# f32 products instead of split f16 products in a four-layer attention and mixture kernel

**Trace summary.** The page is one execution under the profiler, slowest core; times in us unless marked ns, Lnnn a source line. Parts: engine busy times, 40 slices in busy tenths (PEclk is TensorE's granted clock), DMA queues, the critical chain, the costliest instruction groups (busy, mean ns, idle before and its releaser), DMA issues.

```text
span 554.1 us, 9140 instructions
## 1 busy us (share of the span) xinstructions
PE 381.2 (69%) x3252; PEld 263.4 (48%) x3252; DVE 350.1 (63%) x886; ACT 197.2 (36%) x397; POOL 236.5 (43%) x215
## 2 busy tenths in 40 slices
PE   1465988969997886104999999920066585585687
PEld 1344656756675665102666666620023452453555
DVE  5986678757676653864333333307869779769753
ACT  4013434434455354300333333310026245245252
POOL 4959869497765232254697221037042040010000
PEclk9979899999999898656999999975569789798799
DMA  6686473664633000510343122011001000000000
GB/s 225 208 262 226 140 234 127 212 192 152 211 108 120 2 21 20 171 39 17 97 144 100 56 63 60 31 57 55 21 1 38 0 20 1 1 20 1 1 20 20
DMA packets 39675, 48.40 MB, mean 87 GB/s; under 512 B 3056, under 2 KB 31600, under 8 KB 39632
## 3 DMA queue, kind: packets, MB, share of 16 engines
q1 hardware_dynamic: 37760, 42.70, 24.2%
q0 software_dynamic: 1872, 5.11, 3.5%
HBM read 34.31 MB, written 13.50 MB: 86 GB/s over the span
## 4 chain that ended last, share of the span: by engine, by line
PE 40%; DVE 31%; POOL 11%; DMA 6%; issue 5%; ACT 4%; SPq 1%; DVEq 0%; POOLq 0%
POOL we L549 4%; PE dve_b L1432 3%; DMA stage<-in_weights 3%; DVE we L1352 3%; DVE we L1300 3%; DVE nmx L949 2%; PE act_b L1432 2%; POOL we L546 2%; POOL stage L547 2%; DVE work L931 2%; DMA stack_rows<-misc 2%; PE turn_b L1707 2%; PE act_b L1718 2%; PE act_b L1720 2%; PE act_b L1719 2%
## 5 line engine op out<-in xcount | busy, mean ns | idle before, releaser
L949 DVE TENSOR_REDUCE nmx<-dve_b 128x2 bf16<-128x512 f32 (+1 forms) x96 | 59.9, 679 | 4.8 <-PE dve_b L1462 4.5
L1461 PE MATMUL dve_b<-region 128*128 128x128 f16 (+1 forms) x256 | 41.1, 270 | 25.9 <-DVE nmx L949 14.8
L707 ACT ACTIVATE probs<-act_b 128x512 f32<-128x512 f32 x96 | 50.5, 604 | 22.9 <-PE act_b L1491 22.9
L652 POOL TENSOR_TENSOR krstd<-kvar,const 128x2 f32<-128x2 f32 x8 | 5.6, 705 | 117.9 <-DVE kvar L1313 103.3
L549 POOL TENSOR_TENSOR we<-stage,we 128x1024 f16<-128x1024 f32 x24 | 51.0, 2127 | 2.0
L629 POOL DMA_INDIRECT vcols<-token_rows,index x23 | 23.4, 1017 | 53.7 <-PE turn_b L1684 30.2
L1218 DVE TENSOR_TENSOR probs<-turn_b,probs 128x512 f16<-128x512 f32 x23 | 15.9, 691 | 36.0 <-ACT probs L813 36.0
L1461 PEld LDWEIGHTS dve_b<-region 128*128 128x128 f16 x256 | 21.0, 104 | 36.8 <-DVE nmx L949 20.4
L1487 PE MATMUL act_b<-region 128*128 128x256 f16 (+1 forms) x128 | 37.6, 334 | 0.4 <-ACT probs L707 0.4
L1489 PE MATMUL act_b<-nmR,pick 128*128 128x256 bf16 (+1 forms) x256 | 37.8, 250 | 0.0
L546 POOL TENSOR_SCALAR we<-stage 128x1024 f16<-128x1024 f32 x24 | 26.0, 1081 | 22.6 <-DMA stage<-in_weights 22.6
(11 more groups left out here) (245 smaller groups left out, 1119.3 us busy)
## 6 DMA issues: line engine op xcount, KB each, us to landing
stage<-in_weights SPq DMA_DIRECT2D x24, 512.0 KB, 5.0
stage<-in_weights SPq DMA_DIRECT2D x11, 384.0 KB, 3.6
stack_rows<-misc SPq DMA_DIRECT2D x8, 512.0 KB, 3.2
stack_rows<-misc SPq DMA_DIRECT2D x16, 256.0 KB, 3.7
region<-stack_rows SPq DMA_DIRECT2D x16, 256.0 KB, 2.8
region<-stack_rows SPq DMA_DIRECT2D x32, 128.0 KB, 3.2
expert_rows<-probs SPq DMA_DIRECT2D x23, 128.0 KB, 1.9
xres<-in_x SPq DMA_DIRECT2D x4, 256.0 KB, 7.4
```

The lines of the kernel that those rows point to most:

```text
L707: act.activation(probs[:, k % 6, :], act_b(name)[:], ACT.Exp, scale=SCORE_DOWN).then_inc(act_used.sem, 1)
L949: dve.tensor_reduce(nmx[h][:, t, h0:h0 + nh], dve_b(name)[:].rearrange("p (h n) -> p h n", h=nh), X, ALU.max, negate=True).then_inc(dve_us ...
L1461: pe.matmul(bank[:, i, :], qbd_[:, hp, ab, t * P:(t + 1) * P], kst_[:, hp, 0:keys], start=(i == 0), stop=False, skip_group_check=True)
```

**Starting point.**

| | before |
|---|---|
| time, median of 3 | 554.22 us |
| the profiled execution | 555.89 us, its span 554.1 us |
| mean granted clock of PE | 0.877 of full |
| PE busy | 381.2 us (69%), 3252 matmuls |
| DVE busy | 350.1 us (63%) |
| POOL busy | 236.5 us (43%) |
| ACT busy | 197.2 us (36%) |
| DMA | 48.40 MB |

**Reference program.**

```python
x = x + mha(layernorm(x), ctx, ctx)                      # causal
h = layernorm(x)
x = x + block(h, Wq, Wk, Wv, Wo, w_ln1, w_ln2, Wr, Wg, Wu, Wd)
#   block: h + mha(rmsnorm(h) @ Wq.T, ..) @ Wo.T, then
#   + top 2 of 8 experts of width 512 (silu(x Wg.T) * (x Wu.T)) Wd.T
x = x + wkv(w, u, layernorm(x), ctx)                     # a scan over tokens
x = x + mixture(layernorm(x), gate_w, w1, w2, w3, ws1, ws2, ws3)
#   mixture: top 2 of 8 experts of width 128, and a shared one
```

**Change tried.** Weights are loaded as f32 straight to where they are used: no staging, no split on POOL. Every product is one f32 matmul per chunk of the contraction. Turned activations are written once, as f32, by ACT for attention rows, hidden rows of the last mixture and its input (these banks move from the ring turn_b to act_b), and by DVE for the expert blocks. The scales that the f16 halves needed are gone. POOL multiplies Wq, Wk, Wv with the norm's weight once, in place. Each block's offset is loaded into its register one block ahead rather than all 23 before the first block. The scores of attention keep their f16 pairs.

```diff
-            def split(u):
-                kind, c, n = UNITS[u]
-                high, low = (w[:, c:c + n] for w in w_at[kind])
-                s = stage[u % STAGES][:, 0:n]
-                pool.wait_ge(staged[u % STAGES], 16 * (u // STAGES + 1))
-                step(pool.tensor_scalar(high, s, W_UP, 0.0, ALU.mult, ALU.add))
-                step(pool.tensor_scalar(s, s, W_UP, 0.0, ALU.mult, ALU.add))
-                wait_step()
-                pool.tensor_tensor(low, s, high, ALU.subtract).then_inc(w_ready, 1)
...
-            def lower_rows(w):
-                pool.wait_ge(rows_high.sem, rows_high.at(w))
-                pool.tensor_tensor(rows[:, :, DIM:2 * DIM], att_of(w), rows[:, :, 0:DIM], ALU.subtract).then_inc(rows_low.sem, 1)
...
+            pool.wait_ge(a_loaded, 16)
+            for c in range(DC):
+                ins = pool.tensor_scalar(wa[:, c * 3 * DIM:(c + 1) * 3 * DIM], wa[:, c * 3 * DIM:(c + 1) * 3 * DIM], col(COL_LN1 + c), 0.0, ALU.mult, ALU.add)
+            ins.then_inc(a_ready, 1)
...
+            def load_experts(n):
+                nonlocal part
+                for _ in range(n):
+                    sp.dma_start(we[:, part * E0:(part + 1) * E0], w_d[:, A_COLS + part * E0:A_COLS + (part + 1) * E0]).then_inc(e_loaded, 16)
+                    part += 1
...
+            def turned(name, dst):
+                act.wait_ge(act_filled.sem, act_filled.at(name))
+                act.activation(dst, act_b(name)[:].rearrange("p (c n) -> p c n", c=DC), ACT.Copy).then_inc(act_used.sem, 1)
...
-            def hidden_low(k):
-                dve.wait_ge(hid_high.sem, hid_high.at(k))
-                dve.tensor_tensor(hM[k % 2][:, 1, :], turn_b(f"H{k}")[:], hM[k % 2][:, 0, :], ALU.subtract).then_inc(turn_used.sem, 1)
...
-            def hidden_halves(b, t, c):
...
-                dve.tensor_tensor(m16[:, t, 1, e0:e0 + n, :], turn_b(name)[:, 0:n * P].rearrange("p (e n) -> p e n", e=n),
-                                  m16[:, t, 0, e0:e0 + n, :], ALU.subtract).then_inc(turn_used.sem, 1)
...
-            def split_product(out, terms, low_low=False):
-                mm = [(l, r) for lhs, rhs in terms for l, r in ([(lhs[0], rhs[0]), (lhs[0], rhs[1]), (lhs[1], rhs[0])] + [(lhs[1], rhs[1])] * low_low)]
-                for i, (l, r) in enumerate(mm):
-                    ins = pe.matmul(out, l, r, start=(i == 0), stop=(i == len(mm) - 1))
+            def product(out, terms):
+                for i, (l, r) in enumerate(terms):
+                    ins = pe.matmul(out, l, r, start=(i == 0), stop=(i == len(terms) - 1))
                 return ins
...
-                x = xgT[k % 2]
-                for c in range(DC):
-                    high_w, low_w = (we[s][:, off + c * INTER:][:, bass.ds(reg, INTER)] for s in range(2))
-                    pe.matmul(bank(name)[:], x[:, 0, c, :], high_w, start=(c == 0), stop=False)
-                    pe.matmul(bank(name)[:], x[:, 1, c, :], high_w, start=False, stop=False)
-                    ins = pe.matmul(bank(name)[:], x[:, 0, c, :], low_w, start=False, stop=(c == DC - 1))
-                ins.then_inc(bank.filled.sem, 1)
+                product(bank(name)[:], [(xgT[k % 2][:, c, :], we[:, off + c * INTER:][:, bass.ds(reg, INTER)]) for c in range(DC)]).then_inc(bank.filled.sem, 1)
...
-            regs = [pe.value_load(offset[0:1, k:k + 1], min_val=0, max_val=(EXPERTS - 1) * 3 * E0) for k in range(BLOCKS)]
+            regs = {0: weights_of_block(0)}
             for k in range(2):
                 turn_block(k)
             for k in range(BLOCKS + 1):
...
                 if k < BLOCKS:
                     gate_up(act_b, f"G{k}", k, 0, regs[k])
                     gate_up(dve_b, f"U{k}", k, E0, regs[k])
+                    if k + 1 < BLOCKS:
+                        regs[k + 1] = weights_of_block(k + 1)
```

More of the change, by code:

```diff
@@ L47 @@
 B_COLS = W2 + NE1 * DIM
[L50 to L55, removed]
+E_PARTS = {-1: 2, **{s: 3 for s in range(7)}, 7: 1}
+B_PARTS = 9
+B_FIRST = A_COLS + E_COLS
 W_COLS = A_COLS + E_COLS + B_COLS
-STAGES = 3
 INST = 2 * BATCH
@@ L62 @@
 LAST = INST - 1
-UNITS_OF = {-1: 1, **{s: 4 for s in range(5)}, 5: 3, 6: 2, 7: 1}
 NTOK = BATCH * TOK
@@ L152, in ring_events @@
     w = LAST - 1
-    turn += [f"hT{w}", f"ot{LAST}0", f"ot{LAST}1", f"hT{LAST}", "X0", "X1"]
-    act += [f"p{LAST}.{k}" for k in range(6)] + [f"o{LAST}0"] + [f"p{LAST}.{k}" for k in range(6, 12)] + [f"o{LAST}1", f"x2{w}", f"x2{LAST}"]
+    turn += [f"ot{LAST}0", f"ot{LAST}1", "X0", "X1"]
+    act += [f"p{LAST}.{k}" for k in range(3)] + [f"hT{w}"] + [f"p{LAST}.{k}" for k in range(3, 6)] + [f"o{LAST}0"]
+    act += [f"p{LAST}.{k}" for k in range(6, 12)] + [f"o{LAST}1", f"hT{LAST}", f"x2{w}", f"x2{LAST}"]
     dve += [f"rk{w - 1}", f"wo{w}0", f"wo{w}1", f"ix{w - 1}", f"wo{LAST}0", f"wo{LAST}1", f"lg{w}", f"rk{w}", f"lg{LAST}", f"ix{w}", f"rk{LAST}", f"ix{LAST}"]
@@ L170, in ring_events @@
         if c:
-            act += [f"mg{old}{t}{i}" for t in range(TT) for i in range(3)]
-            turn += [f"m{old}00", f"m{old}01"]
+            act += [f"{a}{old}{i}" for a, i in (("mg", "00"), ("mg", "01"), ("mg", "02"), ("mg", "10"), ("m", "00"), ("m", "01"), ("mg", "11"),
+                                                ("m", "02"), ("mg", "12"), ("m", "10"), ("m", "11"), ("m", "12"))]
             dve += [f"gl{old}", f"mu{old}00", f"mu{old}01", f"mu{old}02", f"mu{old}10", f"mu{old}11"]
@@ L177, in ring_events @@
         if c:
-            turn += [f"m{old}{n}" for n in ("02", "10", "11", "12")]
             dve.append(f"mu{old}12")
         if new < BATCH:
-            turn.append(f"x4{new}")
+            act.append(f"x4{new}")
             dve.append(f"yT{new}1")
@@ L188, in high_events @@
 def high_events():
[L190 to L199, removed]
+    return [f"{a}{p}" for p in range(INST) for a in (("k", "q") if p < BATCH else ("pq", "pk"))]
 def kernel_body(nc, x_d, ctx_d, ctxT_d, w_d, c_d, out_d):
@@ L211, in kernel_body @@
         stack_d = nc.dram_tensor("stack_rows", (2, 2, P, 4, 2 * TOK), F16, kind="Internal").ap()
-        rows_d = nc.dram_tensor("token_rows", (NTOK, 2 * DIM), F16, kind="Internal").ap()
+        rows_d = nc.dram_tensor("token_rows", (NTOK, DIM), F32, kind="Internal").ap()
         y_d = nc.dram_tensor("expert_rows", (BLOCKS * P, DIM), F32, kind="Internal").ap()
-        wa = [sb(f"wa{s}", [P, A_COLS], F16) for s in range(2)]
-        we = [sb(f"we{s}", [P, E_COLS], F16) for s in range(2)]
+        wa = sb("wa", [P, A_COLS])
+        we = sb("we", [P, E_COLS])
         region = sb("region", [P, 2 * B_COLS], F16)
-        wb = [region[:, s * B_COLS:(s + 1) * B_COLS] for s in range(2)]
-        w_at = {"a": wa, "e": we, "b": wb}
-        stage = [sb(f"stage{s}", [P, E0]) for s in range(STAGES)]
+        wb = region[:].bitcast(F32)
+        w_gate = wa[:, A_GW:A_GW + DC * EXPERTS]
         const = sb("const", [P, C_COLS])
         identb = sb("identb", [P, P], BF16)
-        identh = sb("identh", [P, P], F16)
         mask_id = sb("mask_id", [P, P], BF16)
@@ L250, in kernel_body @@
         vT = [misc[:, 512 * b:512 * (b + 1)].rearrange("p (c n) -> p c n", c=DC) for b in range(BATCH)]
-        x0T = sb("x0T", [P, 2, DC, TOK], F16)
-        rows = sb("rows", [P, TT, 2 * DIM], F16)
+        x0T = sb("x0T", [P, DC, TOK])[:]
+        rows = sb("rows", [P, TT, DIM])
         nmx = [sb(f"nmx{h}", [P, TT, P], BF16) for h in range(2)]
@@ L317, in kernel_body @@
         sgM = [pf[:, 512 * i:512 * (i + 1)] for i in range(2)]
-        hM = [pf[:, 1024 + 512 * i:1024 + 512 * (i + 1)].bitcast(F16).rearrange("p (s n) -> p s n", s=2) for i in range(2)]
+        hM = [pf[:, 1024 + 512 * i:1024 + 512 * (i + 1)] for i in range(2)]
         yM = [pf[:, 2048 + DIM * i:2048 + DIM * (i + 1)] for i in range(2)]
         vf = vcols[:].rearrange("p a t n -> p (a t n)")
-        xg = [vf[:, DIM * i:DIM * (i + 1)].bitcast(F16) for i in range(3)]
-        xgT = [vf[:, 768 + DIM * i:768 + DIM * (i + 1)].bitcast(F16).rearrange("p (s c n) -> p s c n", s=2, c=DC) for i in range(2)]
-        wf = [we[i][:].bitcast(F32) for i in range(2)]
+        xg = [vf[:, DIM * i:DIM * (i + 1)] for i in range(3)]
+        xgT = [vf[:, 768 + DIM * i:768 + DIM * (i + 1)].rearrange("p (c n) -> p c n", c=DC) for i in range(2)]
+        wf = [we[:, i * (E_COLS // 2):(i + 1) * (E_COLS // 2)] for i in range(2)]
         class Back:
@@ L382, in kernel_body @@
         cleared = sem("cleared")
-        staged = [sem(f"staged{s}") for s in range(STAGES)]
-        w_ready = sem("w_ready")
+        a_loaded = sem("a_loaded")
+        a_ready = sem("a_ready")
+        e_loaded = sem("e_loaded")
         context_ready = signal("context_ready", batches)
@@ L407, in kernel_body @@
         gathered = [sem(f"gathered{i}") for i in range(3)]
-        hid_high = signal("hid_high", range(BLOCKS))
         y_stored = [sem(f"y_stored{i}") for i in range(2)]
         v_loaded = sem("v_loaded")
+        b_loaded = sem("b_loaded")
```

(135 more changed lines are left out.)

202 lines of the change are left out of this document (57 added, 145 removed).

**Forecast.** It took a pipeline of eight attention instances (PE and POOL busy), then 23 expert blocks limited by PE alone, as setting the end. Sum: 28 - 8 + 2 - 9 - 4 + 4 = +13 us, so 567 us, range 553 to 578.

**After the run.** Slower: a run takes 1.6% more time than it did.

| | before | after |
|---|---|---|
| time, median of 4 | 554.56 us (553.28 to 556.2) | 563.5 us (561.96 to 564.24) |
| ratio to before | 1 | 1.0156, 95% interval 1.0121 to 1.0191 |
| profiled execution, its span | 555.89, 554.1 us | 561.96, 560.0 us |
| PE busy | 381.2 us (69%) | 434.4 us (78%) |
| DVE busy | 350.1 us (63%) | 310.1 us (55%) |

A forecast was written before the change was run, and what follows sets the result against it.

The forecast's parts named there:

- The price of f32, read from matmuls that were f32 before: Expert blocks: an f32 matmul of 512 columns takes 0.85 us against 0.65 us for three f16; 23 blocks cost 28 us.
- Register loads: Ahead of the expert blocks, one load left of 23: minus 8 us; the other 22, between matmuls: plus 2 us.
- Attention: First half: taking out POOL's splits saves perhaps 15 us, PE's longer projections take 6 back: minus 9 us.
- The router's end: The router's tail loses the high and low row halves, twice: minus 4 us.
- The last mixture: Last stage: DVE drops about 3.5 us a batch, PE gains 5.8 us, partly on the path: plus 4 us.
- The way to the other side: First half, held by POOL and weight stages far more, gives 30 us back; end near 548 us; chance of faster 0.11.

**Why the prediction was right, and where its terms were off.**

The forecast was slower by 13 us, at 567 us with a range of 553 to 578; it came out slower by 8.9 us, at 563.5 us. Direction, range and main cause came true. That the loss would pass 2%, for which it gave 0.81, did not: it was 1.56%. The main cause of the measured outcome is that TensorE, the only limit of the 23 expert blocks, does an f32 matmul in more time than the three f16 matmuls that it replaces: a block went from 4.56 to 5.82 us and the stage from 109.8 to 138.6 us. With the blocks' products alone put back to three 16-bit passes, the changed kernel took 539.2 us in place of 563.5 us.

- *The price of f32, read from matmuls that were f32 before.* The prediction took two records for an f32 matmul and 0.11 us for a record of 128 columns, and got 0.85 us for 512 columns against 0.65 us for three f16 ones, 28 us for the stage. Measured: 1.72 us for two such matmuls, 0.86 us each, and +28.8 us. Right. One step in it was assumed: the 0.11 us came from f32 transposes, which leave one record each, and was taken for a record of a product; it held. The Trainium skill's page "FP8 and Floating Point Precision", section "TensorE Precision Notes", says that true FP32 takes four passes through the array. By that rule it would be 4/3 of three passes; the trace agrees for 512 columns, at 0.86 to 0.65 us.
- *Register loads.* 23 loads in a row ahead of the first block were put at 8 us, and 2 us of cost between the blocks. The stretch from the last table of tokens to the first product fell from 20.3 to 11.1 us, 9.2 us, and with this part alone made in the kernel before it fell to 11.3 us (the kernel took 548.8 against 555.35 us). Between the blocks the loads cost nothing, neither in the changed kernel nor there.
- *Attention.* This is the term that was mis-sized: 15 us from POOL, of which longer projections would take 6 back, so -9 us. It measured -16.9 us. The 6 us were about right: a set of queries, keys and values went from 3.93 to 5.18 us of PE and an output projection from 1.48 to 1.82 us, 6.4 us in four sets. Chain of waits before (start us, us, what; output projection first):

```profile
155.15 1.48 PE dve_b L1432 x12
...
157.65 1.31 PE act_b L1432 x12
158.96 2.62 PE turn_b L1432 x24
```

  and after:

```profile
138.78 1.82 PE dve_b L1308 x8
141.62 1.73 PE act_b L1308 x8
143.35 3.45 PE turn_b L1308 x16
```

  So, if all of that lay on the path, the gain ahead of it was near 23 us and not 15. The kernel before with its 24 expert units split by one POOL operation instead of three took 539.5 us (555.35 beside it), attention ending 18.4 us sooner. In the kernel before POOL splits from 127.26 to 140.39 us without a pause and only then computes the root of the eighth instance. The prediction read POOL's 24.44 us busy of 30 and named the delayed roots, but gave the 15 us without a working; the delay of the roots added up from slot to slot (with less splitting the root came 7 us sooner at the fourth instance, 14 us at the sixth, 20 us at the eighth) and had to be followed along the chain. That chain was there to be read: from 60 us to the end of attention, splits add up to 30 us in it and loads into staging buffers to 10 us.
- *The router's end.* Two fewer steps for high and low row halves, twice: 4 us forecast, 4.5 us measured.
- *The last mixture.* 4 us forecast, 7.7 us measured. The forecast let PE's extra 5.8 us a batch (4.9 us by busy time, from 26.72 to 31.63 us) hide behind DVE, apart from the down products and the drain. With this mixture's products in three bf16 passes the changed kernel took 553.4 us, and its last stage 10.3 us less. So f32 weighed 10.3 us there, and what DVE was spared, 3.2 us a batch by busy time (33.85 to 30.62 us), returned at most about 2.6 us in all, which is near the spread of the stage. The drain of the last batch is the larger part: from its first router product to the end it went from 23.6 to 29.65 us.
- *The way to the other side.* It was that attention gives back 30 us and the kernel ends near 548 us; with 30 us in the place of 9 the forecast's own sum gives 546 us. POOL held attention for more than the forecast had, but PE set the next bound: in the chain of waits from 60 us to the end of attention PE's pieces went from 54 of 152 us to 108 of 135 us, and POOL's from 33 us to none. The gain ended at 16.9 us.

The terms as measured, -16.9 - 4.5 - 9.2 + 28.8 + 7.7, make +5.9 us for the two profiled executions. Ends of attention in profiles of the same instructions for it were 194.94, 196.76 and 198.70 us, so a part of the 3 us between this and the medians' 8.9 us may be the spread of that stage; no run tells which part. The forecast's terms make +13 us: it allowed 7.9 us too little for attention and 3.2 us too little for the register loads, and the last mixture, 3.7 us too low the other way, made up for a part of that. So the 3.5 us between forecast and result are closer than the terms were, and that part is luck.

**What to carry to other kernels.**

In this kernel splitting f32 operands for three 16-bit products paid where TensorE was the only limit, and its price, paid on another engine, showed where that engine also had the small steps that start the next stage: dropping the splits won 17 us in attention while f32 lost 29 us in the expert blocks, so such a choice is to be weighed stage by stage. A hidden price of a data type can be read from the old trace if any instruction already uses it; count its records against the program's matmuls, and take the distances of the chain rather than the mean of a record. Loads of registers that can be made one iteration ahead, under queued matmuls, need not be made in a row ahead of the loop: that part alone made the old kernel 1.3% faster.

**What the runs showed of the hardware.**

- An f32 matmul with few moving columns is dearer than its columns say. The router's products of 8 columns for one batch of the last mixture, in the chain of waits of the kernel before (16 f16 matmuls) and of the changed kernel (4 f32 matmuls, 8 records):

```profile
530.48 0.56 PE dve_b L1432 x16
```

```profile
530.35 1.03 PE dve_b L1308 x8
```

  0.035 us for an f16 matmul and 0.26 us for an f32 one, with TensorE's clock granted in full in both stretches. The weight loads (PEld) of the same products give the reason that fits, before and then after:

```profile
530.47 0.47 PEld L1432 LDWEIGHTS dve_b<-wa,we 128*128 128x128 f16 x16 [1.65 <-DVE we L1321]
```

```profile
530.31 0.97 PEld L1308 LDWEIGHTS dve_b<-wa,we 128*128 128x128 f32 x8 [0.98 <-DVE xres L1254]
```

  They fill nearly the whole stretch: 16 loads in 0.47 of 0.56 us, 0.03 us each, and 8 loads in 0.97 of 1.03 us, 0.12 us each, of which an f32 matmul has two. By the mean of one record, in which loads overlap, a load of 128x128 f32 takes about twice what one of f16 took before (first the expert blocks' gate products after, then one of the three before; busy us, mean ns).

```profile
L1308 PEld LDWEIGHTS act_b<-we,vcols 128*128 128x128 f32 x92 | 16.2, 197 | 11.6 <-issue 11.6
```

```profile
L1697 PEld LDWEIGHTS act_b<-we,vcols 128*128 128x128 f16 x46 | 4.6, 99 | 3.4 <-issue 0.8
```

  The Trainium skill's page "TensorE: Matmul & The Clock Gate", section "Weight-path perf modes — Fast Weight Load (FWL) and DoubleRow", says that the fast weight load is off for FP32; the two mean times, 197 and 99 ns, agree in direction. No experiment here took weight loads by themselves, so this reason is argued and not shown.
- 16-bit operands read at a step of four bytes, as upper halves of f32 values, cost TensorE little more than packed ones: six matmuls of 512 columns took 1.36 us against 1.30 us.
